# Second attention with queries, keys and values kept apart (32-row and 32-column products) instead of matrices folded over all 16 heads

## The edit

The folded matrices and their 24 parts go. The second attention keeps a query product (`q_t`), scores from four groups of four heads (32 rows of the array each, 308 columns, four banks), values in four groups of 32 output columns, and a product with the output weights. Per tile that is four mask products, four score products, 12 turns, 12 value products, a query and an output product. GpSimd builds the smaller block matrices in the first routing, PE turns those of the values, ACT copies them. VectorE takes the maximum and the subtraction in one instruction each over four banks, and orders its step: logits, rows, sums, residual, then maximum and subtraction; PE does the scores first, then the output product. Tiles that shared space get memory of their own.

```diff
-        def build_block(tensor_tensor, value, b, built):
-            dst = (value_mat[1][:, b * 10:(b + 1) * 10, :].rearrange("p c d -> p (c d)")[:, 0:H1 * NKEY]
-                   if value else score_mat[1][:, b, :])
-            rows = kv1_t[:, value, b * NKEY:(b + 1) * NKEY]
-            tensor_tensor(dst.rearrange("p (h k) -> p h k", k=NKEY), spread(rows, [P, H1, NKEY], 1),
-                          spread(kc("head_rows"), [P, H1, NKEY], 2), ALU.mult).then_inc(built, 1)
-
-
-        def pe_part(pe, n):
-            if n < 3 * B:
-                pe.wait_ge(blk.built_v, n // 3 + 1)
-            else:
-                pe.wait_ge(blk.built_k, n // 3 - B + 1)
-            if n >= 2:
-                pe.wait_ge(blk.copied, n - 1)
-            bank = 2 + n % 2
-            if n >= 3 * B:
-                src = score_part(n)
-                nc.tensor.matmul(ps[:, bank, 0:src.shape[-1]], wqkvo1_sb[:, 0, :], src, start=True,
-                                 stop=True).then_inc(blk.made, 1)
-            else:
-                at, first, group = value_part(n)
-                for c in group:
-                    size = LAYERS[1].chunks[c][1]
-                    last = nc.tensor.matmul(ps[0:size, bank, (c - first) * P:(c - first + 1) * P],
-                                            value_mat[1][:, at + c, 0:size], wqkvo1_sb[:, 3, :],
-                                            start=True, stop=True)
-                last.then_inc(blk.made, 1)
-
...
+        def pool_build_blocks(pool):
+
+            pool.wait_ge(init.mask, KEPT)
+            wait_copied(pool, 9)
+            for rows, dst in ((1, vt_blk), (0, key_blk)):
+                for b in range(B):
+                    nc.gpsimd.tensor_tensor(dst[:, b, :].rearrange("p (h k) -> p h k", k=NKEY),
+                                            spread(kv1_t[:, rows, b * NKEY:(b + 1) * NKEY], [P, GH, NKEY], 1),
+                                            spread(kc("head_local"), [P, GH, NKEY], 2), ALU.mult).then_inc(blk.built, 1)
+
+        BLOCK_BANKS = (0, 2, 3, 6)
+
+        def pe_turn_blocks(pe):
+            for b, bank in enumerate(BLOCK_BANKS):
+                pe.wait_ge(blk.built, b + 1)
+                for c, (a, size) in enumerate(GCHUNKS):
+                    last = nc.tensor.transpose(ps[0:size, bank, c * P:(c + 1) * P], vt_blk[:, b, a:a + size], ident)
+                last.then_inc(blk.turned, 1)
+
+        def act_copy_blocks(act):
+            act.wait_ge(init.zero, 2)
+            for b, bank in enumerate(BLOCK_BANKS):
+                act.wait_ge(blk.turned, b + 1)
+                nc.scalar.activation(value_blk[:, b, 0:2, :], ps[:, bank, 0:2 * P].rearrange("p (c d) -> p c d", d=D),
+                                     ACT.Copy, scale=gate_t[:, 1:2])
+                rows = GCHUNKS[2][1]
...
+        (ROWS_2, RSTD_A_2, NORM_A_2, QUERY_2, SCORES_2, SOFTMAX_2, VALUES_2, OUT_2, RSTD_B_2, NORM_B_2, ROUTER_2,
+         LOGITS_2) = range(12)
+        STEPS_2 = range(NT + LOGITS_2)
+        NC = len(GCHUNKS)
+        seen, seen_twice = NT, 2 * NT
+        q_ps, o_ps, out_ps = ps[:, 6, 2 * P:3 * P], ps[:, 7, 0:P], ps[:, 7, P:2 * P]
+        logit_2_ps = ps[:, 5, 0:E]
+        scores_ps = ps[:, 0:GROUPS, 0:GK].rearrange("p g (h k) -> p g h k", k=NKEY)
+        turn_banks = (4, 5, 4)
+
+        def dve_second_attention(dve):
+            s, L = att, LAYERS[1]
+            for t in STEPS_2:
+                i, = tiles(t, NORM_B_2)
+                if i is not None and i >= DVE_NORMS:
+                    dve.wait_ge(s.xo, seen + i)
+                    norm_b(dve, nc.vector.tensor_scalar, NT, i)
+                i, = tiles(t, LOGITS_2)
+                if i is not None:
+                    dve.wait_ge(s.logit, seen + i + 1)
+                    nc.vector.tensor_tensor(logits[:, i, :], logit_2_ps, rb[:, 1, :], ALU.add).then_inc(s.logit_out, 1)
+                i, = tiles(t, ROWS_2)
+                if i is not None:
+                    dve.wait_ge((s.y0, s.y1, s.y2, s.y3)[i // TPB], 16)
+                    nc.vector.scalar_tensor_tensor(base[:, i, :], base[:, i, :], coef[:, 0, i:i + 1],
+                                                   res[:, i, :], ALU.mult, ALU.add).then_inc(s.base, 1)
...
+                i, = tiles(t, SOFTMAX_2)
+                if i is not None:
+                    dve.wait_ge(s.exp, seen + i + 1)
+                    nc.vector.tensor_reduce(rec[:, i % 2, 0, :], expd[i % 2].rearrange("p (h k) -> p h k", k=NKEY),
+                                            AX.X, ALU.add).then_inc(s.sum, 1)
+                    dve.wait_ge(s.sum, seen + i + 1)
...
+                i, = tiles(t, OUT_2)
+                if i is not None:
+                    dve.wait_ge(s.pv, seen + i + 1)
+                    nc.vector.tensor_tensor(res[:, i, :], out_ps, base[:, i, :], ALU.add).then_inc(s.res, 1)
+                    dve.wait_ge(s.res, seen + i + 1)
+                    nc.vector.bn_stats(stats[:, 2 + i % 2, :], res[:, i, :]).then_inc(s.st_b, 1)
...
+                i, = tiles(t, SCORES_2)
+                if i is not None:
+                    dve.wait_ge(s.scores, seen_twice + i + 1)
+                    nc.vector.tensor_reduce(mx[:, :].rearrange("p (g h) -> p g h", g=GROUPS), scores_ps, AX.X,
+                                            ALU.max).then_inc(s.max, 1)
+                    dve.wait_ge(s.max, seen + i + 1)
+                    if i >= 1:
+                        dve.wait_ge(s.exp, seen + i)
+                    nc.vector.tensor_tensor(by_head(sub), scores_ps,
+                                            spread(mx[:, :].rearrange("p (g h) -> p g h", g=GROUPS),
+                                                   [P, GROUPS, GH, NKEY], 3), ALU.subtract).then_inc(s.sub, 1)
+        def act_second_attention(act):
+            s, L = att, LAYERS[1]
+
+            nc.scalar.preload_act_table_set("natural_log_exp_and_others")
+            for t in STEPS_2:
+                i, = tiles(t, SOFTMAX_2)
+                if i is not None:
+                    act.wait_ge(s.sub, seen_twice + i + 1)
+                    nc.scalar.activation(expd[i % 2], sub, ACT.Exp, scale=L.scale).then_inc(s.exp, 1)
+                i, i_router = tiles(t, QUERY_2, ROUTER_2)
+                if i_router is not None:
+                    act.wait_ge(s.xo_turned, seen + i_router + 1)
+                if i is not None:
+                    act.wait_ge(s.xn_turned, seen + i + 1)
+                    nc.scalar.copy(xn_t[:, i % 2, :], xn_ps).then_inc(s.xn_t, 1)
+                if i_router is not None:
+                    if i_router >= 2:
+                        act.wait_ge(s.logit, seen + i_router - 1)
+                    nc.scalar.copy(xo_t[:, i_router % 2, :], xo_ps).then_inc(s.xo_t, 1)
+                i, i_query = tiles(t, VALUES_2, QUERY_2)
+                for c in range(NC):
+                    if i is not None:
+                        size = GCHUNKS[c][1]
+                        act.wait_ge(s.turned, seen_twice + i * NC + c + 1)
+                        nc.scalar.copy(probs_t[0:size, c * GROUPS:(c + 1) * GROUPS, :],
+                                       ps[0:size, turn_banks[c], :].rearrange("p (g n) -> p g n", g=GROUPS)
+                                       ).then_inc(s.probs_t, 1)
+                    if c == 1 and i_query is not None:
+                        act.wait_ge(s.q, i_query + 1)
+                        nc.scalar.copy(q_t[:, i_query % 2, :], q_ps).then_inc(s.q_t, 1)
+                if i is not None:
+                    act.wait_ge(s.o, i + 1)
+                    nc.scalar.copy(o_t[:, :], o_ps).then_inc(s.o_t, 1)
...
+        def pe_second_attention(pe):
+            s = att
+            pe.wait_ge(ffn[0].y, LAYERS[0].slots)
+            pe.wait_ge(blk.built, 2 * B)
+            rows_of = [slice(32 * g, 32 * g + 32) for g in range(GROUPS)]
+
+            def turn_probs(i, c):
+                a, size = GCHUNKS[c]
+                for g in range(GROUPS):
+                    last = nc.tensor.transpose(ps[0:size, turn_banks[c], g * P:(g + 1) * P],
+                                               expd[i % 2][:, g * GK + a:g * GK + a + size], ident)
+                last.then_inc(s.turned, 1)
+
+            for t in STEPS_2:
+                i, = tiles(t, SCORES_2)
+                if i is not None:
+                    pe.wait_ge(s.q_t, i + 1)
+                    if i >= 1:
+                        pe.wait_ge(s.sub, seen_twice + i)
+                    for g in range(GROUPS):
+                        one = slice(32 * g, 32 * g + 1)
+                        nc.tensor.matmul(ps[:, g, 0:GK], kcb("ones")[one, :],
+                                         spread(drop[one, i // TPB, :], [1, GH, NKEY], 1), start=True, stop=False)
+                    for g in range(GROUPS):
+                        last = nc.tensor.matmul(ps[:, g, 0:GK], q_t[rows_of[g], i % 2, :],
```

(129 more changed lines are left out.)

410 lines of the change are left out of this document (206 added, 204 removed).

## The computation

```python
x = x + tanh(g_xattn[0]) * L0_xattn(layernorm(x), ctx)          # 8 heads of 64
x = x + tanh(g_ffn[0])   * L0_ffn(layernorm(x))                 # 8 experts, top 1
x = x + tanh(g_xattn[1]) * L1_xattn(layernorm(x), ctx, ctx, valid_lens)   # 16 heads of 8
x = x + tanh(g_ffn[1])   * L1_ffn(layernorm(x))                 # 8 experts, top 2

def L1_xattn(queries, keys, values, valid_lens, Wq, Wk, Wv, Wo):
    q = einsum('bsd,hde->bhse', queries, Wq)                    # 16 heads, 8 each
    k = einsum('bsd,hde->bhse', keys, Wk)
    v = einsum('bsd,hde->bhse', values, Wv)
    scores = einsum('bhqe,bhke->bhqk', q, k) / sqrt(8)
    scores = where(pos > valid_lens, -1e6, scores)
    out = einsum('bhqk,bhke->bhqe', softmax(scores), v)
    return concat_heads(out) @ Wo
```

## Where the time went without the edit

| | |
|---|---|
| time, median of 3 runs | 465.54 us (464.72 to 468.51) |
| span of the profiled execution | 467.1 us |
| busy PE, DVE, POOL, ACT | 383.1, 292.0, 248.6, 198.7 us |
| first attention | about 18 to 100 us |
| first routing and experts | about 100 to 183 us |
| second attention | about 189 to 325 us |
| second routing, experts, sum | about 325 to 467 us |

### One profiled run, no edit

The page is one execution under the profiler, slowest core; times in us unless marked ns, Lnnn a source line. Parts: engine busy times, 40 slices in busy tenths (PEclk is TensorE's granted clock), DMA queues, the critical chain, the costliest instruction groups (busy, mean ns, idle before and its releaser), DMA issues.

```text
span 467.1 us, 8347 instructions
## 1 busy us (share of the span) xinstructions
PE 383.1 (82%) x2534; PEld 306.0 (66%) x2535; DVE 292.0 (63%) x780; ACT 198.7 (43%) x544; POOL 248.6 (53%) x227
## 2 busy tenths in 40 slices
PE   2879999977999999779999999986159988888800
PEld 1557888754999996226667676675049978777700
DVE  1668889855555552385877877774856654545524
ACT  3456777645223332332454464453504423232322
POOL 0398868603677754232446455350247777777722
PEclk9989999976999999795999999999558999999955
DMA  7890000000111110940000000000001111111153
GB/s 224 319 316 10 12 19 18 25 23 11 43 50 46 45 39 31 318 131 1 0 13 8 12 13 6 13 12 24 0 23 47 52 51 51 55 46 51 51 166 124
DMA packets 19347, 29.17 MB, mean 62 GB/s; under 512 B 4349, under 2 KB 11313, under 8 KB 19185
## 3 DMA queue, kind: packets, MB, share of 16 engines
q1 hardware_dynamic: 14625, 19.56, 12.9%
q0 software_dynamic: 3968, 8.13, 5.3%
q10 hardware_dynamic: 720, 1.05, 0.6%
HBM read 21.52 MB, written 7.21 MB: 61 GB/s over the span
## 4 chain that ended last, share of the span: by engine, by line
PE 51%; POOL 22%; issue 12%; DVE 5%; DMA 5%; ACT 3%; SPq 0%; ACTq 0%; POOLq 0%; DVEq 0%
PE ps L989 12%; PE ps L701 9%; PE ps L722 8%; PE ps L999 6%; POOL y_scratch L940 6%; POOL xg L933 6%; PE ps L663 4%; POOL work L619 4%; POOL xn L632 3%; PE ps L698 3%; POOL xo L614 2%; DMA xg<-xn_scratch,ids_get 2%; PE ps L327 1%; DVE base L1407 1%; PE ps L405 1%
## 5 line engine op out<-in xcount | busy, mean ns | idle before, releaser
L989 PE MATMUL ps<-xg_t,score_mat 128*128 128x128 f32 x680 | 89.9, 282 | 0.5 <-DVE score_mat L1045 0.2
L619 POOL TENSOR_TENSOR work<-work,rec 128x616 f32<-128x616 f32 (+1 forms) x30 | 52.0, 1734 | 65.5 <-DVE rec L506 65.5
L989 PEld LDWEIGHTS ps<-xg_t,score_mat 128*128 128x128 f32 x680 | 82.7, 195 | 2.1 <-issue 1.3
L940 POOL DMA_INDIRECT y_scratch<-y_out,ids_put x62 | 64.2, 1035 | 29.0 <-DVE y_out L1068 16.0
L933 POOL DMA_INDIRECT xg<-xn_scratch,ids_get x62 | 61.7, 995 | 30.0 <-issue 17.1
L701 PE MATMUL ps<-score_mat,xn_t 128*128 128x462 f32 (+1 forms) x160 | 70.2, 538 | 1.8 <-ACT xn_t L553 1.7
L999 PE MATMUL ps<-w_down,work 128*128 x496 | 65.2, 275 | 0.1
L722 PE MATMUL ps<-value_mat,probs_t 128*128 128x128 f32 (+1 forms) x480 | 61.4, 281 | 1.1 <-ACT probs_t L570 1.1
L999 PEld LDWEIGHTS ps<-w_down,work 128*128 128x128 f32 x496 | 60.2, 192 | 0.3 <-issue 0.3
L722 PEld LDWEIGHTS ps<-value_mat,probs_t 128*128 128x128 f32 (+1 forms) x480 | 57.2, 194 | 2.0 <-ACT probs_t L570 1.4
L570 ACT COPY probs_t<-ps 128x512 f32<-128x512 f32 (+1 forms) x96 | 36.2, 430 | 52.0 <-PE ps L663 51.4
(11 more groups left out here) (158 smaller groups left out, 522.7 us busy)
## 6 DMA issues: line engine op xcount, KB each, us to landing
shared<-in_w SPq DMA_DIRECT2D x1, 4096.0 KB, 18.8
xn_scratch<-xo SPq DMA_DIRECT2D x32, 64.0 KB, 1.6
shared<-in_w SPq DMA_DIRECT2D x1, 2048.0 KB, 11.4
base<-y_scratch SPq DMA_DIRECT2D x6, 256.0 KB, 3.8
res<-in_x SPq DMA_DIRECT2D x1, 1024.0 KB, 7.0
xg<-xn_scratch,ids_get POOLq DMA_INDIRECT x62, 2.6
y_scratch<-y_out,ids_put POOLq DMA_INDIRECT x62, 2.3
wkv_sb<-in_wkv SPq DMA_DIRECT2D x1, 512.0 KB, 3.9
```

The costliest lines, as they stand in the source:

```text
L619: tensor_tensor(e, e, spread(rec[:, i % 2, 1, 0:layer.heads], [P, layer.heads, NKEY], 2), ALU.mult).then_inc(att.probs, 1)
L940: pool.indirect_dma_start(y_dram, bass.IndirectOffsetOnAxis(ap=ids_put[:, j:j + 1].bitcast(U32), axis=0), y_out[:, j % RING, :], None).the ...
L989: last = nc.tensor.matmul(bank[:, c % 4 * P:(c % 4 + 1) * P], w_slot[:, q, c * P:(c + 1) * P], xg_t[:, q, :], start=True, stop=True)
```

## Measured

The edit saved 3.1% of the run time.

The changed kernel takes 452.71 us (452.06 to 453.36, 4 runs); the kernel before, with the runs taken beside it, 467.02 us (464.72 to 472.17, 4 runs). The ratio is 0.969, 95% interval 0.965 to 0.974: 3.1% faster. The profiled executions span 467.1 us before and 450.8 us after, 16.3 us apart.

A forecast was written before the change was run, and what follows sets the result against it. The prediction took PE to bound the second attention, with VectorE the bound after the change. Gains of 7 + 5 + 2 + 2 + 1 = 17 us from 465.5 gave 448.5 us, predicted as 449, range 436 to 466.

The forecast's parts named there:

- Overlap of the groups: Second attention, PE: products on four groups of 32 rows overlap, so scores and mask fall from about 3.3 to 1.2 to 1.5 us.
- VectorE's chain as the new bound: Second attention: PE needs 4 to 6 us of a step, so VectorE's chain bounds it at about 6.8 us.
- Sixteen steps at 0.45 us each, 7 us: Second attention: 16 steps, each shortened from 7.26 to about 6.8 us, gain 7 us.
- a way to lose everything: Second attention: groups don't overlap or PE's clock halves; PE needs 8.8 us a step, 480 us; slower by over 1%: 0.12.
- The fill, 1 us: Start of the second attention: its fill waits for the last folding parts; removing them gains 1 us.
- 5 us in the first attention: First attention: PE has little slack in its 4.30 us step, so nine removed parts give back about 5 us.
- 2 in the preparation: Preparation: VectorE's three block builds at 21 to 25 us slow the first norm on GpSimd; removal gains 2 us.
- 2 in the first routing: First routing: the parts sit ahead of the gather list's product; removal gains 2 us.

## Afterwards

### Why the prediction was right in sum and wrong in several of its terms

**The outcome.** The forecast was 449 us, in a range of 436 to 466; the time is 452.7 us, 3.1% below the kernel before (467.0 us). The main cause: products on separate 32-row and 32-column groups of the array overlap, so that PE stops bounding the second attention. With every product spread over the whole array, in the same number and order, the kernel took 472.0 us, 0.9% above the kernel before, where the changed kernel is 3.1% below it; four score products took 2.17 us there and 0.63 us in the changed kernel. The second cause is the folding work (the 24 parts) that went: the kernel before without it took 463.2 us, 1.1% less than with it. The Trainium skill, page "TensorE: Matmul & The Clock Gate", section "Part 3: Packing small matmuls", lists 3.07 times for four products of 32 rows and 512 columns; the trace shows the same kind of gain, 2.17 / 0.63 = 3.4 with 308 columns.

**Overlap of the groups.** The prediction took it from four products of 64 rows in the preparation and expected 1.2 to 1.5 us for scores and mask; they took about 0.8 us (253.38 to 254.14 us). Its mechanism was right and the gain larger than forecast. It left open whether column groups overlap too: they do, 1.10 us for twelve value products (0.36 of it a wait) against 2.68 us over the whole array. PE is busy for 4.5 us of a step at full clock, within the forecast's 4 to 6.

**VectorE's chain as the new bound.** Right: exp, sums, reciprocal, residual, maximum, subtraction, one behind the other, were put at 6.8 us a step, and the step is 6.51 us at full clock. The chain was read from durations of the kernel before.

**Sixteen steps at 0.45 us each, 7 us.** This term failed, though the chain behind it held. Of the eleven steps between the fourth and the fifteenth exp seven took 6.50 to 6.62 us, against 7.19 on average before, but four took 7.45 to 7.67 us, so that the sum was 3.3 us; and the end of the pipeline lost 2.7 us, since PE no longer speeds up there: before, the last exp followed after 4.18 us, because PE had no more scores to make; after, it followed after 6.49 us, VectorE's chain as in every other step. The slow steps come with PE's granted clock: 0.60 to 0.64 over the four slow steps, 0.89 to 1.00 over six of the other seven, and 0.74 over one that still took 6.52 us. Before them PE waits for the subtraction, in gaps of up to 2.8 us. One slow step of the changed kernel, from exp to exp:

```profile
226.04 1.23 ACT L744 ACTIVATE work<-work 128x1232 f32<-128x1232 f32 x1 [1.52 <-DVE work L732]
226.15 0.45 PE L826 MATMUL ps<-drop,kb_sb 1*128 1x308 bf16 x4 [2.58 <-DVE work L732]
226.36 1.26 PE L829 MATMUL ps<-key_blk,q_t 32*128 32x308 f32 x8
227.55 0.80 PE L835 MATMUL ps<-wqkvo_sb,o_t 128*128 128x128 f32 x2
...
231.07 1.44 DVE L732 TENSOR_TENSOR work<-ps,mx 128x1232 f32<-128x1232 f32 x1
...
232.85 0.27 ACT L768 COPY o_t<-ps 128x128 f32<-128x128 f32 x1 [0.55 <-PE ps L872]
...
233.63 1.22 ACT L744 ACTIVATE work<-work 128x1232 f32<-128x1232 f32 x1
```

The four score products take 1.19 us to the next product (226.36 to 227.55) where they took 0.63 at full clock. So the turns and value products end late, and ACT's copy of their output, at 232.85 us, comes after the subtraction has ended (232.51). Exp stands behind that copy in ACT's order and starts 1.1 us after the subtraction's end (0.04 in a normal step); the sums waited up to 1.6 us for it. With ten turns (transposes of the identity that nobody reads) put into each of those gaps the clock was 1.00, the slow steps were gone, and the kernel took 448.4 us, 4.4% below the kernel before; the eleven steps took 71.7 us instead of 75.9. So the clock took about 4 us. The prediction named it only as a way to lose everything, with 8.8 us for each of the sixteen steps. The same page of the Trainium skill, section "Part 1: The HAM clock gate", says that throttled is the default state and activity releases it; the steps agree, 0.80 granted over the eleven with the gaps and 1.00 with them filled. Ahead of the first experts sixteen such turns did not hold the clock: it was 0.54 while they ran.

**The fill, 1 us.** Wrong in size and in cause. From the landing of the expert results to the fourth exp the kernel gained 9.6 us, the largest term of all. It isn't the last folding parts, which the prediction named: without them this stretch took 37.5 us, with them 37.8. It is the overlap of the 32-row and 32-column products: spread over the whole array, in the changed kernel's own order, they left the stretch at 37.5 us, where the changed kernel takes 28.1. These first steps run at a low clock in both kernels, so cheaper PE work counts for more in them: before, the distance from the second exp to the third was 13.53 us at a granted clock of 0.63, and the same one took 6.74 us after, at 0.61, and 10.72 us with the products over the whole array, at 0.70.

**The parts ahead of the second attention, 5 us in the first attention, 2 in the preparation, 2 in the first routing.** 7.4 us came by the first gather (the preparation 2.7, the steps of the first attention about 2.9, routing 1.8), of which the experts gave 2.3 us back: with the parts gone, the granted clock was 0.50 in their first microseconds, where it had been 1.00. The kernel before without the parts lost the same (2.2 us). That the clock is the cause of this loss isn't shown: sixteen turns put ahead of the experts didn't hold it, and the stretch stayed as long. In the preparation the kernel before has four block builds on VectorE, from 19.3 to 24.9 us, where the prediction counted three. The steps gave less than the 5 us forecast; the first of them ran at a granted clock of 0.55 where it had been 1.00 with the parts in between. No term of the sum had a price for that.

**The two orders.** The change has VectorE do the sums ahead of the residual and PE the scores ahead of the output product. The prediction put the chain together in that order and didn't ask whether it was a good one. It isn't: with the residual ahead of the sums and the output product ahead of the scores the kernel took 438.1 us, 6.3% below the kernel before. The residual fills the time of exp, its product the time of the subtraction. With only VectorE's order turned round the kernel took 449.6 us, as the residual waits 0.56 us in a step for its product; with only PE's turned round it took 450.9 us, as VectorE still waits for exp. So the change has about half of what its own products give in the other order. Some of that difference is the clock again: 0.92 granted over the eleven steps with both orders turned round, 0.80 in the changed kernel.

In sum, 17 us forecast and 16.3 us between the profiled executions (14.3 between the medians) agree in part by luck: the fill, 8.6 us more than thought, made up for the steps, the drain, the first attention and the experts.

### What to carry to other kernels

- When a step's bound moves from PE to VectorE, write down VectorE's chain through one step with the other engines' work in it, and put into each wait (exp here) an operation whose input can be ready by then; check both engines' orders together, as one alone may give little (452.7 to 438.1 us here for both, 449.6 and 450.9 for one).
- PE with gaps may lose its clock: read the granted clock of the stretches where the change takes work from PE, and price a share of the steps at the slow rate (here four of eleven, 7.5 to 7.7 us instead of 6.5).
- Count fill and drain of a pipeline apart from its steps. Here the fill gained 9.6 us and eleven steps 3.3 us.

### What the runs showed of the hardware

- Products on different row groups overlap, and so do products on different column groups that stream 128 rows each: a float32 product of 308 columns took 0.54 us in a row of whole-array products and 0.16 us in a group of four (0.63 / 4). A value product took 0.22 us over the whole array (2.68 / 12) and 0.06 us on a quarter of the columns (0.74 / 12, without the wait).
- After the four 32-row products the weights of the next 128-row product loaded only 0.42 us after the last load had ended:

```profile
253.39 0.33 PEld L829 LDWEIGHTS ps<-key_blk,q_t 32*128 32x128 f32 x8
254.14 0.30 PEld L835 LDWEIGHTS ps<-wqkvo_sb,o_t 128*128 128x128 f32 x2 [0.42 <-issue]
```

In the kernel with whole-array products that gap is absent (load at 266.42 us, ahead of the product at 266.67 us). The Trainium skill, page "TensorEngine Tiling (Array Packing)", section Key Properties, says that a change of tiling mode drains the engine; this row agrees with it, though another cause of the gap isn't excluded. It costs little here because PE isn't the bound.
- With ten turns put into each of PE's gaps of up to 2.8 us the granted clock was 1.00 through the steps (0.69 to 0.82 in stretches without them). With sixteen ahead of the first experts it fell to 0.54 while they ran, and was 0.50 behind them, as it was in the kernel that leaves them out.
